# First expert weights read from DRAM for each block of slots, in place of copies from resident weights

**Profile.** One profiled execution on the slowest core, in us unless ns is written; L12 is line 12 of the kernel. 1 busy time (PEld: TensorE's weight loads), 2 busy tenths in 40 slices (PEclk: granted clock), 3 DMA queues, 4 the chain that ended last, 5 costly groups with the idle time before them and its releaser, 6 DMA issues.

```text
span 613.8 us, 15487 instructions
## 1 busy us (share of the span) xinstructions
PE 442.0 (72%) x4017; PEld 392.9 (64%) x4018; DVE 333.7 (54%) x1584; ACT 275.3 (45%) x956; POOL 264.9 (43%) x277
## 2 busy tenths in 40 slices
PE   3772004999999997377677778774099999999920
PEld 2561004999999997255555556553099999999910
DVE  5777001444444443378888888875434444444438
ACT  4551002666666665134333333322066666666610
POOL 1777772455554455000224342436434445555420
PEclk9999999999999999578988988896589999999975
DMA  8912111222222221211111110101212222222247
GB/s 255 318 55 90 57 53 45 67 65 68 64 67 67 69 64 32 85 35 36 33 57 54 54 53 19 34 23 56 80 50 66 64 66 68 63 67 66 62 182 235
DMA packets 48758, 46.73 MB, mean 76 GB/s; under 512 B 8269, under 2 KB 39538, under 8 KB 48720
## 3 DMA queue, kind: packets, MB, share of 16 engines
q1 hardware_dynamic: 39648, 28.80, 16.7%
q0 software_dynamic: 8640, 17.06, 8.5%
q10 hardware_dynamic: 432, 0.42, 0.2%
HBM read 26.03 MB, written 21.14 MB: 77 GB/s over the span
## 4 chain that ended last, share of the span: by engine, by line
PE 53%; DVE 15%; POOL 11%; issue 10%; DMA 4%; ACT 4%; SPq 0%; DVEq 0%; POOLq 0%; ACTq 0%
PE bank L1001 22%; PE bank L1011 20%; POOL slot_rows L405 11%; DVE x_rows L804 4%; DVE weights L817 3%; PE scores L991 3%; PE scores L1060 3%; PE bank L930 2%; DVE stats L555 2%; ACT q_pair L503 1%; ACT sent L448 1%; DMA got<-slot_rows 1%; PE bank L1048 1%; DVE v_padded L822 1%; DMA slot_rows<-sent,place_i 1%
## 5 line engine op out<-in xcount | busy, mean ns | idle before, releaser
L413 POOL DMA_INDIRECT pick_rows<-result,target_i x142 | 139.5, 983 | 158.7 <-DVE target_i L762 144.6
L485 ACT ACTIVATE hidden_t<-bank,w_now 128x128 f32<-128x128 f32 x568 | 161.9, 368 | 94.1 <-PE bank L1001 94.1
L405 POOL DMA_INDIRECT slot_rows<-sent,place_i x128 | 123.8, 967 | 162.0 <-DVE place_i L635 127.8
L1001 PE MATMUL bank<-got_t,w_now 128*128 128x128 f32 x1136 | 155.7, 281 | 1.6
L1011 PE MATMUL bank<-w,hidden_t 128*128 x1136 | 150.8, 276 | 0.8 <-ACT hidden_t L485 0.8
L1001 PEld LDWEIGHTS bank<-got_t,w_now 128*128 128x128 f32 x1136 | 141.3, 196 | 7.7 <-issue 7.7
L1011 PEld LDWEIGHTS bank<-w,hidden_t 128*128 128x128 f32 x1136 | 139.0, 193 | 1.2 <-issue 1.2
L770 DVE TENSOR_TENSOR result<-bank,bias 128x128 f32<-128x128 f32 x142 | 41.5, 292 | 102.6 <-PE bank L1011 102.6
L991 PE MATMUL scores<-consts,got 128*128 128x128 f32 x142 | 39.8, 280 | 66.6 <-DMA got<-slot_rows 66.6
L753 DVE SCALAR_TENSOR_TENSOR target<-got,tile_expert 128x1 int32<-128x1 uint32 x142 | 30.4, 214 | 92.8 <-DMA got<-slot_rows 46.0
L745 DVE COPY w_now<-w 128x516 f32 x142 | 61.6, 434 | 10.3 <-ACT hidden_t L485 7.8
(11 more groups left out here) (103 smaller groups left out, 476.3 us busy)
## 6 DMA issues: line engine op xcount, KB each, us to landing
got<-slot_rows SPq DMA_DIRECT2D x142, 66.0 KB, 1.8
w<-in_W SPq DMA_DIRECT2D x16, 256.0 KB
back<-pick_rows SPq DMA_DIRECT2D x16, 256.0 KB, 2.7
w<-pick_rows SPq DMA_DIRECT2D x8, 512.0 KB, 6.8
pick_rows<-result,target_i POOLq DMA_INDIRECT x142, 2.3
slot_rows<-sent,place_i POOLq DMA_INDIRECT x128, 2.3
out_rows<-x_rows SPq DMA_DIRECT2D x8, 256.0 KB, 2.8
slot_rows<-zero_rows SPq DMA_DIRECT2D x16, 66.0 KB, 1.9
```

The costliest lines, as they stand in the source:

```text
L405: nc.gpsimd.indirect_dma_start(out=slot_rows, out_offset=bass.IndirectOffsetOnAxis(ap=place_i[:, n:n + 1].bitcast(U32), axis=0), in_=sent[ ...
L413: nc.gpsimd.indirect_dma_start(out=pick_rows, out_offset=bass.IndirectOffsetOnAxis(ap=target_i[:, j.slot(4):j.slot(4) + 1].bitcast(U32), a ...
L485: last = nc.scalar.activation(hidden_t[:, u, c * TILE:(c + 1) * TILE], ps_hidden_t[u][:, c * TILE:(c + 1) * TILE], ACT.Relu, bias=w1_now[: ...
L1001: last = nc.tensor.matmul(ps_hidden_t[u][:, c * TILE:(c + 1) * TILE], w1_now[:, u, c * TILE:(c + 1) * TILE], got_t[:, u, :], start=True, s ...
```

**Timings so far.**

| what | value |
| --- | --- |
| time, median of 3 runs | 617.65 us (617.27 to 617.92) |
| the profiled execution, its time and its span | 615.65 us, 613.8 us |
| first expert stage, from the first row load to the last product | 98.0 to about 242 us |
| second expert stage, the same | 441.5 to about 585 us |
| start of the first products of two blocks four apart, in the chain of waits | 502.90 and 510.78 us |
| SyncE's waits for the target computation, 110 to 225 us | 67.1 us in 59 waits |
| GpSimd's first scatter of rows, and the step from one to the next | 15.25 us, 1.26 us |

**Computes.**

```python
def expert_step(acc, params):
    w1, bb1, w2, bb2, c = params
    h = jax.nn.relu(jnp.einsum('bsd,df->bsf', x, w1) + bb1)      # 128 -> 512
    y = jnp.einsum('bsf,fd->bsd', h, w2) + bb2                   # 512 -> 128
    return (acc + y * c[..., None], None)
...
x = x + 0.5 * _L0_ffn_ref(_layernorm(x, axis=-1), ...)
x = x + _L0_attn_ref(_layernorm(x, axis=-1), ...)
x = x + 0.5 * _L0_ffn_ref(_layernorm(x, axis=-1), ...)
```

**Modification.** The host joins each expert's first weights and its bias columns into one array of 128 rows of 516 numbers per expert. SyncE reads one expert's array for every block into a ring of four `w1_now`, right after the block's row load, and waits for the relu four blocks earlier before it does so. The row in DRAM comes from a new array `w1_row`, made by VectorE beside `expert_offset`. The resident `w1`, its eight loads, the load and the transpose of the first bias, and VectorE's copy per block go away. The buffer that the last step used in the place of `w1` becomes one of its own.

```diff
-WEIGHT_LOADS = 2 * EXPERTS + 7
+WEIGHT_LOADS = EXPERTS + 6
...
-        w1 = sb("w1", [D, EXPERTS * EXPERT_STEP])
+        last_first = sb("last_first", [TILE, PAIRS // 2 * PAIR * TOP_K * D])
...
-        w1_now = sb("w1_now", [D, 2, EXPERT_STEP])
+        w1_now = sb("w1_now", [D, 4, EXPERT_STEP])
...
             for e in range(EXPERTS):
-                sp.dma_start(w1[:, e * EXPERT_STEP:e * EXPERT_STEP + FF], W1[e, :, :]).then_inc(weights_loaded, 16)
...
             def load_rows(first, count):
+                _, values = nc.values_load_multi_w_load_instructions(
+                    w1_row[0:1, bass.ds(first.n, count)], engines=[mybir.EngineType.SP], min_val=0,
+                    max_val=(EXPERTS - 1) * D,
+                    skip_runtime_bounds_check_because="a sum of EXPERTS - 1 comparisons times D")
+                for i in range(count):
+                    w1_rows[first.turn is None, first.c + i] = values[i]
...
             def load_tile(f, j):
-                at = row(j)
+                at, w1_at = row(j)
 
                 wait_step(sp, expert[f]["got_t_ps"], j.after(-4))
                 wait_step(sp, expert[f]["token_ready"], j.after(-4))
                 sp.dma_start(got[:, j.slot(4), :], slot_rows[bass.ds(at, TILE), :]).then_inc(gathered[f][j.slot(4)], 16)
+
+                wait_step(sp, expert[f]["hidden_t_ready"], j.after(-4))
+                sp.dma_start(w1_now[:, j.slot(4), :], W1b[bass.ds(w1_at, D), :])\
+                  .then_inc(w1_fetched[f][j.slot(4)], 16)
...
             def relu_tile(f, j):
 
                 u = j.slot(2)
+                wait_slot(act, w1_fetched[f], j)
...
+                nc.vector.tensor_scalar(w1_row[:, :], tile_expert[:, :], float(D), None, ALU.mult)\
+                  .then_inc(r["w1_rows_ready"], 1)
...
-            def copy_w1(f, j):
-
-                at = offset(j)
-
-                wait_step(dve, expert[f]["hidden_t_ready"], j.after(-2))
-                nc.vector.tensor_copy(w1_now[:, j.slot(2), :], w1[:, bass.ds(at, EXPERT_STEP)])\
-                  .then_inc(expert[f]["w1_copied"], 1)
...
             def first_product(f, j):
...
-                wait_step(pe, expert[f]["w1_copied"], j)
+                wait_slot(pe, w1_fetched[f], j)
...
+def w1_and_bias(weight, bias):
+
+    import numpy as np
+
+    columns = np.asarray(bias).reshape(EXPERTS, FF_CHUNKS, TILE).transpose(0, 2, 1)
+    return np.concatenate([np.asarray(weight), columns], axis=2).reshape(EXPERTS * D, EXPERT_STEP)
```

More of the change, by code:

```diff
@@ L122, in run_steps, with build @@
         body(Step(c))
-def build(nc, x_in, router_w, router_b, W1, b1, W2, b2, Wq, Wk, Wv, Wo, consts_in, score_decay_in, out):
+def build(nc, x_in, router_w, router_b, W1b, W2, b2, Wq, Wk, Wv, Wo, consts_in, score_decay_in, out):
     ctx = ExitStack()
@@ L154, in build @@
         bias_router = sb("bias_router", [TILE, EXPERTS])
-        w1 = sb("w1", [D, EXPERTS * EXPERT_STEP])
+        last_first = sb("last_first", [TILE, PAIRS // 2 * PAIR * TOP_K * D])
         w2 = sb("w2", [TILE, EXPERTS * EXPERT_STEP])
         bias2 = sb("bias2", [TILE, EXPERTS * EXPERT_STEP])
-        bias1_rows = sb("bias1_rows", [EXPERTS * FF_CHUNKS, TILE])
         before_bf = sb("before_bf", [TILE, TILE], BF16)
@@ L198, in build @@
         tile_expert = sb("tile_expert", [TILE, SLOT_TILES])
+        w1_row = sb("w1_row", [TILE, SLOT_TILES], I32)
         expert_offset = sb("expert_offset", [TILE, SLOT_TILES], I32)
@@ L217, in last_back @@
             width = PAIR * TOP_K * D
-            half = (w1, w2)[b // (PAIRS // 2)]
+            half = (last_first, w2)[b // (PAIRS // 2)]
             b %= PAIRS // 2
@@ L257, in build @@
         x_loaded = {piece: sem(f"x_loaded_{piece.start}") for piece in (range(0, 2), range(2, 5), range(5, PAIRS))}
-        consts_ready, bias1_ps, bias1_ready = sem("consts_ready"), sem("bias1_ps"), sem("bias1_ready")
+        consts_ready = sem("consts_ready")
         router_zeroed, tokens_ready, v_zeroed = sem("router_zeroed"), sem("tokens_ready"), sem("v_zeroed")
@@ L266, in build @@
         scattered = [sem(f"scattered_{f}") for f in range(2)]
-        route = [sems("chain totals_ps ends_ready ends_cleared gap_ready exp_ready rows_ready experts_ready beyond_ready", f"route{f}")
+        route = [sems("chain totals_ps ends_ready ends_cleared gap_ready exp_ready w1_rows_ready rows_ready experts_ready beyond_ready", f"route{f}")
                  for f in range(2)]
-        expert = [sems("got_t_ps got_t_ready w1_copied hidden_t_ps hidden_t_ready result_ps "
+        expert = [sems("got_t_ps got_t_ready hidden_t_ps hidden_t_ready result_ps "
                        "result_ready token_ready target_ready", f"ffn{f}") for f in range(2)]
+        w1_fetched = [ring(f"w1_fetched_ffn{f}", 4) for f in range(2)]
         gathered = [ring(f"gathered_ffn{f}", 4) for f in range(2)]
@@ L306, in _ @@
             for e in range(EXPERTS):
-                sp.dma_start(w1[:, e * EXPERT_STEP:e * EXPERT_STEP + FF], W1[e, :, :]).then_inc(weights_loaded, 16)
                 sp.dma_start(w2[:, e * EXPERT_STEP:e * EXPERT_STEP + FF].rearrange("p (c d) -> p c d", d=D),
                              W2[e, :, :].rearrange("(c p) d -> p c d", p=TILE)).then_inc(weights_loaded, 16)
-            sp.dma_start(bias1_rows[:, :], b1.rearrange("e (c p) -> (e c) p", p=TILE)).then_inc(weights_loaded, 16)
             sp.dma_start(bias2[:, :].rearrange("p (e f) -> p e f", e=EXPERTS)[:, :, 0:D],
@@ L316, in _ @@
                 sp.dma_start(w, source).then_inc(weights_loaded, 16)
-            rows = {}
+            rows, w1_rows = {}, {}
             def load_rows(first, count):
+                _, values = nc.values_load_multi_w_load_instructions(
[4 more added lines that the diff above has]
+                    w1_rows[first.turn is None, first.c + i] = values[i]
                 _, values = nc.values_load_multi_w_load_instructions(
@@ L331, in row @@
                     load_rows(j, 1)
-                return rows[key]
+                return rows[key], w1_rows[key]
             def load_tile(f, j):
-                at = row(j)
+                at, w1_at = row(j)
                 wait_step(sp, expert[f]["got_t_ps"], j.after(-4))
@@ L353, in load_tiles @@
                 rows.clear()
+                w1_rows.clear()
                 clear_ends(f)
@@ L356, in load_tiles @@
                 sp.wait_ge(route[f]["rows_ready"], 1)
+                sp.wait_ge(route[f]["w1_rows_ready"], 1)
                 sp.wait_ge(scattered[f], PICKS * 16)
@@ L486, in relu_tile @@
                                                 ps_hidden_t[u][:, c * TILE:(c + 1) * TILE], ACT.Relu,
-                                                bias=w1_now[:, u, FF + c:FF + c + 1])
+                                                bias=w1_now[:, j.slot(4), FF + c:FF + c + 1])
                 last.then_inc(expert[f]["hidden_t_ready"], 1)
@@ L779, in expert_step @@
                     guard_target(f, s.after(1))
-                if s.after(3).within(SLOT_TILES):
-                    copy_w1(f, s.after(3))
             def run_experts(f):
@@ L785, in run_experts @@
                 run_steps(dve, SLOT_TILES, 4, 0, 3, lambda s: expert_step(f, s),
-                          group=lambda first: load_offsets(first, 7))
+                          group=lambda first: load_offsets(first, 4))
             def add_pick(f, k, b):
@@ L899, in _ @@
             dve.wait_ge(weights_loaded, 16 * WEIGHT_LOADS)
[L901 to L905, removed]
             run_experts(0)
@@ L1001, in first_product @@
                     last = nc.tensor.matmul(ps_hidden_t[u][:, c * TILE:(c + 1) * TILE],
-                                            w1_now[:, u, c * TILE:(c + 1) * TILE], got_t[:, u, :],
+                                            w1_now[:, j.slot(4), c * TILE:(c + 1) * TILE], got_t[:, u, :],
                                             start=True, stop=True)
@@ L1125, in _ @@
             pe.wait_ge(weights_loaded, 16 * WEIGHT_LOADS)
-            nc.tensor.transpose(bank6[:, 0:EXPERTS * FF_CHUNKS], bias1_rows[:, :],
-                                identity[0:EXPERTS * FF_CHUNKS, 0:EXPERTS * FF_CHUNKS]).then_inc(bias1_ps, 1)
             run_experts(0)
@@ L1174 @@
         "hidden_states": L0_attn_hidden_states, "router_w": L0_ffn_router_w, "router_b": L0_ffn_router_b,
-        "W1": L0_ffn_W1, "b1": L0_ffn_b1, "W2": L0_ffn_W2, "b2": L0_ffn_b2,
+        "W1b": w1_and_bias(L0_ffn_W1, L0_ffn_b1), "W2": L0_ffn_W2, "b2": L0_ffn_b2,
         "Wq": L0_attn_Wq, "Wk": L0_attn_Wk, "Wv": L0_attn_Wv, "Wo": L0_attn_Wo,
```

**Outcome.** Change in run time: +1.2%.

The changed kernel took 624.15 us (median of 4 runs, 622.60 to 625.11) against 617.46 us for the kernel before on the same chip: a ratio of 1.0125, with a 95% interval of 1.0105 to 1.0144. It is slower. The quotient of these two medians is 1.0108, inside that interval. The profiled execution has a span of 622.4 us where it was 613.8 us; this pair lies 8.6 us apart, the medians 6.7 us.

What follows compares the result with a forecast made beforehand. TensorE was taken to set the pace in the expert stages, busy 84.46 of 85 us, with the steady part unchanged. Later stage starts, 0.8 us each and 1.7 us for two, made 617.65 + 1.7 = 619.3 us, range 617.3 to 623.5 us.

Steps and rivals of the forecast that it cites:

- VectorE's copy of 434 ns per block is off the path: Expert stages: VectorE is busy 38.98 of 85 us and copies run blocks ahead, so removing them gains nothing.
- Loading 2 MB less at the start gains nothing: Kernel start: first scatters run on GpSimd at a fixed pace up to the first stage, so less loading gains nothing.
- The reads fit beside the rest: Expert stages: 258 KB per block, about 0.85 us of all queues per 1.97 us, share 0.43 on top of 0.23, fits.
- So the steady part should stay as it is: Settled blocks of the expert stages: four blocks take 7.88 us, TensorE sets the pace, and no time is gained or lost.
- The start of each stage: Head of both expert stages: first product 1 us later, slow clock hides a little; 0.8 us per stage, 1.7 us for two.
- the second block's rows: Start of each stage: these row loads are issued 0.5 to 0.9 us later than before.
- The row loads of the kernel before: Start of a stage before the change: seven row loads go out back to back from 98.04 us.
- landed behind 0.85 us of weights: Start of each stage: the second block's rows land behind 0.85 us of weights, which arrive first around 101.3 us.
- The slow first blocks: First blocks of each stage: their slow clock hides a little of the 1 us delay, leaving 0.8 us per stage.
- The way to no loss: Stage starts: rows and weights land side by side, first product moves by only 0.3 us, time stays at 617.9 us.
- The tail on the slow side: Expert stages: SyncE or the queues fall behind TensorE; 0.1 us per block over 142 blocks would be 14 us.

Runs made afterwards that it cites:

- both cures: Changed kernel with the weights' wait moved from TensorE to ScalarE and each stage's first four weights asked for before the scatter wait: 616.04 us, ratio 0.9999.
- moving the operation behind the product: Changed kernel with TensorE's wait for a block's weights, and its register operation, placed one block earlier, behind the turn's first product: 623.08 us, ratio 1.0105.

**Why the prediction was right and wrong.**

The change made the kernel slower, 624.15 us against 617.46 us (ratio 1.0125, interval 1.0105 to 1.0144). Slower was forecast, but at 619.3 us with a range up to 623.5 us, and the time lies outside it. Two causes make up the loss, each shown by runs. The larger one in the timed runs is the late start of the two expert stages: the weight reads stand between the row loads on SyncE and in the queues. With the reads alone put into the kernel before, and used by no engine, it took 620.72 us against 616.10 us, 4.6 us more, and its trace has both starts late by 3.5 us together. With the first four blocks' weights asked for before the wait for the scatters, the changed kernel took 618.67 us (ratio 1.0034). The other cause is TensorE's wait on a ring of four semaphores. Put alone into the kernel before, with no reads, that ring cost 1.9 us (617.95 against 616.10 us); with the wait moved to ScalarE, the changed kernel took 621.44 us (ratio 1.0094). The two costs, each measured alone, add up to 6.5 of the 6.7 us of loss. With both cures the kernel took 616.04 us against 615.75 us (ratio 0.9999, 0.9981 to 1.0018). The shares are rough: the traces of the kernel before and the changed one have 3.5 us in the starts and 4.6 us in the stages.

- VectorE's copy of 434 ns per block is off the path, so removing it gains nothing: right. VectorE's busy time in the second stage's stretch fell by 14 us, and the kernel with both cures, which has no copies either, is as fast as the one before.
- Loading 2 MB less at the start gains nothing: right. The last scatter ahead of the first stage came 0.26 us later, not earlier.
- The reads fit beside the rest, 0.85 us of queue time per block and a DMA share of 0.66: right for the settled turns, where the share is 0.74. With the reads added to the kernel before and used by no engine, four blocks took 7.88 us as before; but four of the 32 turns were longer, by 1.6 us together, which was not foreseen. SyncE did not fall behind either; it still waits 78 us for other engines.
- "So the steady part should stay as it is": this step failed. It followed bytes and issues and did not look at how TensorE waits. The copy had one counting semaphore; reads that are in flight together signal on four, and for a wait on slot and round the sequencer works out a value with a register operation. Over a turn it has no more of these than before, but one now stands at the turn's head, ahead of the first product. The Trainium skill's page "DMA: Bandwidth & Descriptors", section "Why a DMA increments its semaphore by 16 and not by 1", asks for that ring: "One semaphore per in-flight slot, not one per stream." No run here lets reads in flight share one. Each turn of four blocks went from 7.88 to 8.03 us, with TensorE idle for 0.21 us at its head instead of 0.06. With only the ring put into the kernel before, and no reads, a turn took 7.98 us and the kernel 1.9 us more; with the wait on ScalarE and all reads, 7.88 us. Of the 0.15 us, 0.10 are thus the ring on TensorE by itself. The other 0.05 us went away with the wait too. In the trace they show mostly as a shorter lead of the sequencer over the matrix work: at the branch it is 0.62 us ahead of the last transpose in the changed kernel, 0.66 with the ring alone, 0.69 before. What shortens the lead stays open.
- The start of each stage was named as the place of the loss, with the right mechanism, but mis-sized. The forecast was 0.8 us per stage and 1.7 us for two (twice 0.8 is 1.6). The time from the last scatter to the first product grew by 1.49 and 1.97 us in the trace, 3.5 us together. The early weights took the loss in the medians from 6.7 to 2.6 us. In the first stage the second block's rows did follow 0.85 us later, as put (0.5 to 0.9 us). The row loads of the kernel before were taken as going out back to back, but a register load stood between them, 0.85 us from the first to the second. Two things were left out: the first rows themselves go out 0.33 and 0.29 us later, behind a second register load on SyncE, and in the second stage the second block's rows follow 1.2 us later. That they then landed behind 0.85 us of weights was too much: they took 0.31 and 0.46 us longer. The slow first blocks hid 0.18 and 0.85 us of the delay in this pair: from the first product to that of the third block, 4.57 and 5.23 us before, 4.39 and 4.38 us after. Much of that is luck, as the stretch took 4.33 to 5.69 us over all the traces. That it is the clock is shown for the second stage alone, where the granted clock from 446 to 449 us was 0.50 (1.2 GHz); from 101 to 105 us, in the first, it was 1.00 (2.4 GHz), though the products were slow there too.
- The way to no loss, rows and weights landing side by side, did not happen: TensorE waited 1.46 us for the second block's rows in the first stage, 0.28 us before.
- The tail on the slow side was sought in SyncE or the queues; SyncE kept up, and what the time lost beyond the forecast came from TensorE's own instruction stream and from starts twice as late as forecast.

**What to carry to other kernels.**

When an engine that sets the pace takes its data from a DMA in place of another engine's copy, price the new wait as well as the bytes: count what its sequencer does between the last instruction of a loop turn and the first of the next. An engine with idle time can wait on the ring in its place and pass the news on through a semaphore that is waited for anyway. And where a stage begins behind a long wait, look at which loads could be asked for before it: four weight reads that depend on nothing behind that wait were worth 4 to 5 us of 624.

**What the runs showed of the hardware.**

A wait alone, with no change in what is moved or computed, changed TensorE's loop by 0.10 us in 7.88. The sequencer's rows of the kernel before, at the end of one turn and the head of the next (line, instruction, count, ns min/median/max, first and last start), and the weight load of the last transpose in the timeline:

```profile
L116 PEldq COMPARE_BRANCH  x1: 215/215/215, 525.5 to 525.5; - x1
L116 PEldq FUSED_REGOPS  x1: 68/68/68, 525.8 to 525.8; - x1
```

```profile
526.10 0.14 PEld L991 LDWEIGHTS scores<-consts,got 128*128 128x128 f32 x1
526.49 0.97 PEld L1001 LDWEIGHTS bank<-got_t,w_now 128*128 128x128 f32 x8 [0.24 <-issue]
```

From the branch at 525.5 us, the sequencer takes about 1 us (branch, register operation, a register load of 329 ns, a wait of 51 ns) until the next product's weights load at 526.49 us, while the last matrix work handed over ahead, the transpose, starts at 526.21 us and takes 0.27 us. TensorE runs dry there in both kernels, for up to 0.06 us before and 0.21 us after the change, so an operation more in that stretch shows. It was not expected that moving the operation behind the product would return only 0.04 us: the stretch fell from 1.08 to 0.96 us, but the sequencer's lead at the branch fell too, from 0.62 to 0.55 us. The Trainium skill's page "Perfetto Trace Analysis", section "Tensor Engine Instruction (MATMUL, LD_WEIGHTS)", has matrix instructions pushed into a queue while the sequencer goes on to the next; the trace agrees, since the branch begins 0.6 us ahead of the last transpose's weight load. On the other side, a DMA share of 0.74 instead of 0.23, at 199 GB/s, left the settled turn unchanged at 7.88 us, in the changed kernel with the wait on ScalarE.
